# Attention values with the head innermost, in a macaron block on one core

### What does this kernel compute?

```python
def attn(x):                                   # H = 16, HD = 32
    q = apply_rope((x @ wq.T).reshape(b, s, H, HD))
    k = apply_rope((x @ wk.T).reshape(b, s, H, HD))
    v = (x @ wv.T).reshape(b, s, H, HD)
    scores = einsum('bshd,bstd->bsht', q, k) / sqrt(HD)
    weights = softmax(scores)
    return einsum('bsht,bstd->bshd', weights, v).reshape(b, s, 512) @ wo.T

def ffn(x):                                    # 512 -> 2048 -> 512
    hidden = fwht(silu(x @ W1.T) * (x @ W3.T))
    return hidden @ W2.T

x = x + 0.5 * ffn(layernorm(x))
x = x + attn(layernorm(x))
x = x + 0.5 * ffn(layernorm(x))
```

### Which lines change?

The rows of the value weight are put in another order on the host, so that the projection gives each token's values as (feature, head), with the head innermost, where they were (head, feature). The product of weights and values then takes the values in that order as they lie. The order of the product's own elements, of its sum and of everything behind it stays the same, and so do the number and the shapes of the instructions.

```diff
+        def values_at(slot):
+
+            if isinstance(slot, int):
+                return tok[:, slot, :].rearrange("p (d t) -> p d t", d=HD)
+            return tok[:, bass.ds(slot, 1), :].rearrange("p o (d t) -> p (o d) t", d=HD)
+
...
-            v = tok_at(8 + s).rearrange("p t d -> p d t")
+            v = values_at(8 + s)
             return eng.tensor_tensor(product_buffer(buf).rearrange("p (h d t) -> p h d t", h=2, d=HD),
                                      wide(scores[:, half, g:g + 2, None, :], 2, HD), wide(v[:, None, :, :], 1, 2), ALU.mult)
...
+    def feature_major(w):
+
+        return np.asarray(w).reshape(HEADS, HD, D).transpose(1, 0, 2).reshape(D, D)
+
...
-        "attn_raw": np.stack([contraction_major(w, D)[0] for w in (L0_attn_wq, L0_attn_wk, L0_attn_wv, L0_attn_wo)]),
+        "attn_raw": np.stack([contraction_major(w, D)[0] for w in (L0_attn_wq, L0_attn_wk, feature_major(L0_attn_wv), L0_attn_wo)]),
```

### What did one profiled run look like?

One profiled execution on the slowest core, in us unless ns is written; L12 is line 12 of the kernel. 1 busy time (PEld: TensorE's weight loads), 2 busy tenths in 40 slices (PEclk: granted clock), 3 DMA queues, 4 the chain that ended last, 5 costly groups with the idle time before them and its releaser, 6 DMA issues.

```text
span 2721.6 us, 32324 instructions
## 1 busy us (share of the span) xinstructions
PE 2576.9 (95%) x11328; PEld 2098.7 (77%) x11328; DVE 2207.1 (81%) x2482; ACT 540.5 (20%) x829; POOL 391.5 (14%) x171
## 2 busy tenths in 40 slices
PE   4999888999999999999999999999999999988699
PEld 3777667888887878888888888878888788876587
DVE  8556998888878888888888888788888888889812
ACT  1321121121211212212111212112122121111111
POOL 5033881000000000000000000000000000178400
PEclk7999998999999999999999999999999999999899
DMA  5571441455515554255524555155542555234344
GB/s 187 202 292 55 153 148 47 163 198 202 187 61 185 202 188 158 104 188 199 188 93 170 191 199 189 61 185 201 190 156 105 186 199 188 78 131 146 108 173 166
DMA packets 91642, 437.02 MB, mean 161 GB/s; under 512 B 8896, under 2 KB 15296, under 8 KB 58304
## 3 DMA queue, kind: packets, MB, share of 16 engines
q1 hardware_dynamic: 83616, 420.65, 42.8%
q10 hardware_dynamic: 7968, 15.73, 1.6%
HBM read 402.79 MB, written 33.55 MB: 160 GB/s over the span
## 4 chain that ended last, share of the span: by engine, by line
PE 66%; DVE 16%; DMA 13%; issue 2%; SPq 1%; POOL 1%; ACT 1%; POOLq 0%; DVEq 0%; ACTq 0%
PE gu L310 16%; PE gu L311 15%; PE gu L312 15%; DMA w_up<-up_pairs 12%; PE acc L310 6%; PE acc L312 6%; PE acc L311 6%; DVE prod L225 4%; DVE mixed L824 3%; DVE scores L822 2%; DVE hid L771 1%; DVE gated L767 1%; DVE tok L1001 1%; PE gu L348 1%; SPq L291 1%
## 5 line engine op out<-in xcount | busy, mean ns | idle before, releaser
L310 PE MATMUL gu<-xt,w_up 128*128 128x512 f32 x2048 | 808.4, 395 | 45.3 <-DVE w_up L975 26.3
L311 PE MATMUL gu<-xt,w_up 128*128 128x512 f32 x2048 | 798.9, 390 | 0.0
L312 PE MATMUL gu<-xt,w_up 128*128 128x512 f32 x2048 | 798.7, 390 | 0.0
L310 PEld LDWEIGHTS gu<-xt,w_up 128*128 128x128 f32 x2048 | 385.4, 188 | 157.5 <-DMA w_up<-up_pairs 42.9
L225 DVE TENSOR_TENSOR prod<-scores,tok 128x1024 f32<-128x1024 f32 x216 | 493.4, 2284 | 0.8
L312 PEld LDWEIGHTS gu<-xt,w_up 128*128 128x128 f32 x2048 | 385.3, 188 | 81.7
L310 PE MATMUL acc<-w_down,hid 128*128 128x512 f32 x960 | 386.0, 402 | 63.8 <-DVE hid L771 63.7
L311 PEld LDWEIGHTS gu<-xt,w_up 128*128 128x128 f32 x2048 | 385.4, 188 | 77.6
L767 DVE TENSOR_TENSOR gated<-gated,gu 128x512 f32<-128x512 f32 x256 | 174.7, 682 | 283.7 <-ACT gated L524 283.3
L311 PE MATMUL acc<-w_down,hid 128*128 128x512 f32 x960 | 382.2, 398 | 0.0
L312 PE MATMUL acc<-w_down,hid 128*128 128x512 f32 x960 | 381.4, 397 | 0.0
(11 more groups left out here) (103 smaller groups left out, 2239.6 us busy)
## 6 DMA issues: line engine op xcount, KB each, us to landing
w_up<-up_pairs SPq DMA_DIRECT2D x240, 1024.0 KB, 5.6
w_down<-down_pairs SPq DMA_DIRECT2D x240, 512.0 KB, 3.3
up_pairs<-w_up SPq DMA_DIRECT2D x16, 1024.0 KB, 4.9
prod<-up_raw SPq DMA_DIRECT2D x16, 512.0 KB, 6.0
down_pairs<-w_attn SPq DMA_DIRECT2D x4, 2048.0 KB, 10.6
x_in<-x ACTq DMA_DIRECT2D x7, 1024.0 KB, 5.4
out<-x_out ACTq DMA_DIRECT2D x7, 1024.0 KB, 4.9
tok<-attn_raw SPq DMA_DIRECT2D x4, 1024.0 KB, 12.4
```

Source lines behind the costliest of these rows:

```text
L310: nc.tensor.matmul(o, w_hi, m_hi, start=first, stop=False)
L311: nc.tensor.matmul(o, w_hi, m_lo, start=False, stop=False)
L312: return nc.tensor.matmul(o, w_lo, m_hi, start=False, stop=last)
```

### How long did it take before?

| what | before |
|---|---|
| time, median of 3 runs | 2731.99 us (2727.44 to 2732.8) |
| span of the profiled execution | 2721.6 us (no time of its own is given for it) |
| TensorE busy | 2576.9 us (95%) |
| VectorE busy | 2207.1 us (81%) |
| ScalarE busy | 540.5 us (20%) |
| GpSimd busy | 391.5 us (14%) |
| chain that ended last | PE 66%, DVE 16%, DMA 13%, issue 2% |
| mean granted TensorE clock | 0.980 |

### What was expected?

The prediction took TensorE to bound the steady blocks and VectorE's value products the two blocks shared with GpSimd. From 2732 us it subtracted 39 us (shared) and 4 us (steady) to get 2689 us, range 2670 to 2710.

### Did it help?

The edit saved 1.6% of the run time.

| what | before | after |
|---|---|---|
| time, median (range) | 2730.58 us (2727.44 to 2732.8, 4 runs) | 2685.68 us (2681.89 to 2688.37, 4 runs) |
| ratio, 95% interval | | 0.9844 [0.9829, 0.9858] |
| span of the profiled execution (its time) | 2721.6 us (no time given) | 2684.4 us (2686.21 us) |
| VectorE busy | 2207.1 us | 2012.8 us |
| GpSimd busy | 391.5 us | 357.0 us |

The account below looks back on a forecast made before the run.

Parts of the forecast that it names:

- Where the gain would lie: Each microsecond saved in the shared blocks counts as time; of about 165 us freed in the steady blocks, nearly none.
- The price of one product alone: VectorE's value product in the steady blocks falls from 2.08 to 1.22 us, the score product's time alone.
- The price of one in a shared block: VectorE's value product beside GpSimd falls from 3.92 to 2.29 us, the score product's time there.
- the term of 39 us: Saving in the shared blocks: 24 VectorE value products, each from 3.92 to 2.29 us, all on the path.
- GpSimd's share: GpSimd's value products fall from 3604 ns towards its score products, so GpSimd doesn't become the new bound.
- The 4 us for late steps in the steady blocks: Steady blocks: 4 us saved at the few steps where the hidden tile comes late.
- The way to the other side: Shared blocks: contention keeps products near 3.9 us, denser GpSimd delays 32 VectorE steps by 0.2 us: 2738 us; slower given 0.03.
- a sum of 43: The two forecast savings together: 39 us in the shared blocks and 4 us in the steady blocks.

### Why was the prediction right?

The main cause: in the two blocks whose attention products VectorE shares with GpSimd, VectorE sets the pace (busy for 172.50 of 179.61 us in the first), and its 24 value products there fell from 3.87 to 2.55 us each, 31.7 us in all, out of 36.7 us by which these stretches became shorter in the two traces. Two causes add up in them: with contiguous reading for VectorE alone the 24 products fell by 19.6 us, and with contiguous reading there for GpSimd alone by 12.0 us, since VectorE waits behind GpSimd's products and these became shorter. With contiguous runs in these blocks alone the kernel took 2692.67 us, ratio 0.9872 [0.9850, 0.9893]; with contiguous runs everywhere else but there, 2727.21 us, ratio 0.9999 [0.9990, 1.0009].

- **Where the gain would lie: right.** The forecast took each saved microsecond of the shared blocks as time and nearly all of the steady blocks' saving as nothing. The shared stretches lost 18.6 and 18.1 us. In the steady blocks VectorE's busy time fell by 157 us, and the stretch took 1904.66 us after 1903.86. TensorE sets the pace there; what VectorE gained it spends waiting. The page's rows of the gating product, ahead of which it waits for ScalarE, first before and then after, show it in the idle time (the number behind the second bar):

```profile
L767 DVE TENSOR_TENSOR gated<-gated,gu 128x512 f32<-128x512 f32 x256 | 174.7, 682 | 283.7 <-ACT gated L524 283.3
```

```profile
L773 DVE TENSOR_TENSOR gated<-gated,gu 128x512 f32<-128x512 f32 x256 | 175.2, 684 | 428.9 <-ACT gated L530 428.9
```

- **The price of one product alone: right.** The score product, already read in runs, was taken as the measure: 1.22 us forecast, 234.28 us for 192 measured, which is 1.22.
- **The price of one in a shared block: too low.** The forecast took 2.29 us from the score product in the same blocks; it came to 2.55, from 3.87 and not the 3.92 that it had worked out. So the term of 39 us was 31.7 us. What a product pays there is its own 1.22 us and a wait behind GpSimd's running product, 1.33 us in the mean, and that wait is what is left of GpSimd's product when VectorE's starts, between 0.37 and 1.73 us into it. The price of another instruction at another place in the order doesn't carry over.
- **GpSimd's share: missed.** The forecast let GpSimd's products become faster (3604 to 2839 ns, as expected) only so that GpSimd wouldn't become the bound. In fact that is worth half of the gain. With the old reading for GpSimd alone the kernel took 2709.10 us, and with the old reading for VectorE's products in the shared blocks alone 2707.07 us, where the kernel before took 2726.55 in the same set of runs. GpSimd's shorter products shorten VectorE's waits: in its value products by 12 us in all (the run where GpSimd alone reads in runs), and in its other two-operand work. The subtraction that makes `hid` went from 18.66 to 17.28 us in the first shared block and from 19.43 to 17.45 in the stretch with the second one. It follows GpSimd's reading: in the first shared block it took 18.76 us with the old reading for GpSimd alone and 17.29 with the old reading for VectorE alone (in this order: window and its length in us, busy us and count, granted clock, DMA share, GB/s):

```profile
247.59:418.10 170.51, 18.76 (x16) 0.92 0.40 145
...
244.90:415.71 170.81, 17.29 (x16) 0.92 0.40 145
```

These 3.4 us and smaller ones beside them make up the rest of the 36.7 us, near the 39 forecast for another reason.

- **The 4 us for late steps in the steady blocks: not there.** With contiguous runs in the steady blocks alone, the steady blocks took 1905.3 us, where they took 1903.9 before.
- **The way to the other side** was that contention and not the step of the reads sets the price, so that nothing is gained. Contention does set nearly half of the price (1.79 of 3.87 us before), but it is made of GpSimd's own reading, which the change shortens too.

The total of 2689 us lay 3 us from the measured 2685.68, partly by luck: 36.7 us of the shared stretches stand against a sum of 43, while the timed medians differ by 45. Most of the gap between 37 and 45 is that the traced execution of before was a short one. Wherever both are on record, an execution's time is 1.7 to 1.9 us above its span, so a span of 2721.6 us means a time near 2723.4 us (an estimate from those differences), 7 us under the median and below all four times of before. What made the timed executions longer than that one no trace shows. With contiguous runs in the shared blocks alone the timed gain was 34 us in another set of runs, near the 37 of the traces. Whether the steady blocks add a few microseconds to a timed execution when the shared ones are fast isn't settled: the kernel after was not run in that set.

### What carries over to other kernels?

A faster instruction is worth its saving only in the stretches that its engine bounds: here 24 of 216 products carried the VectorE side of the gain, and the other 192, with 166 us saved, carried nothing when they alone were changed (ratio 0.9999). Where two engines work side by side on the same memory, an instruction's busy time has its own work and a wait in it; take the two apart by looking where its end stands to the end of the other engine's instruction, and count the other engine's speed-up as a gain of your own. Lay out an operand that is read many times so that the innermost loop runs through neighbours; if a weight makes the operand, its rows can be reordered on the host, at no device time.

### What did the runs show of the hardware?

- A VectorE product with one operand read at every 32nd element costs 2.08 us for 1024 elements, and 1.22 us with that operand in runs of 512; the other operand came in runs of 16, repeated, and with it the product took as long as the score product (1.22 us). The Trainium skill ("Vector Engine (DVE) Microarchitecture Reference", Measured stream behaviour on trn2) says that a port keeps its full rate only while the elements come in runs of two or more neighbouring words that start on an 8-byte boundary. The trace agrees, with 1.22 against 2.08 us; no run here tried pairs.
- GpSimd pays for the same step too: two value products that ran one after the other took 6.87 us with it and 5.72 us without, and the same 6.87 and 5.73 us when VectorE's reading was the other one.
- VectorE and GpSimd, both with two operands in the same memory, did not share the time but took turns: in six traces VectorE's value product ended 1.76 to 1.95 us (values at every 32nd element) or 1.08 to 1.09 us (contiguous values) after GpSimd's running one, whenever it had started. It goes the other way too: a GpSimd value product that started during VectorE's ended 2.67 to 2.87 us (its own values at every 32nd element) or 2.19 to 2.30 us (contiguous) after it, and with VectorE's values alone made contiguous the mean of 32 GpSimd products fell from 3604 to 3392 ns. The Trainium skill ("SBUF — State Buffer", Summary: rules for kernel authors) says that, where VectorE has two inputs in SBUF and GpSimd reads SBUF, the second to issue is blocked until the first is done. The trace agrees, with these ends. What the traces add is that the wait stands in the profile as busy time: VectorE's share of 99% in a shared stretch (67.48 of 68 us, after the change) has the waiting in it.
